# New tables for the order of every engine's steps and for the counts of zero products in an eight-layer graph and expert kernel

**Profile.** How to read it: one execution, slowest core, us unless ns; L and a number is a source line. 1 busy time by engine, 2 the same in 40 slices (tenths; PEclk the granted TensorE clock), 3 DMA queues, 4 the chain that set the end, 5 groups by cost and what they waited for, 6 DMA issues and landing times.

```text
span 474.9 us, 7565 instructions; the slowest of 8 cores (471.2 to 474.9 us)
## 1 busy us (share of the span) xinstructions
PE 438.1 (92%) x2380; PEld 306.1 (64%) x2380; DVE 338.7 (71%) x881; ACT 329.9 (69%) x636; POOL 161.0 (34%) x262
## 2 busy tenths in 40 slices
...
DMA packets 30680, 30.19 MB, mean 64 GB/s; under 512 B 5216, under 2 KB 20352, under 8 KB 30640
## 3 DMA queue, kind: packets, MB, share of 16 engines
...
## 4 chain that ended last, share of the span: by engine, by line
PE 72%; DVE 10%; ACT 9%; issue 4%; DMA 3%; SPq 1%; POOL 0%; DVEq 0%; ACTq 0%
PE bank L719 6%; PE bank L721 6%; PE bank L720 6%; PE bank L733 5%; PE bank L69 5%; PE bank L738 4%; PE bank L740 4%; PE bank L739 4%; PE bank L415 4%; PE bank L425 3%; DMA probT<-in_adj 3%; ACT score L236 2%; PE bank L384 2%; DVE m_scaled_y L635 2%; PE bank L433 2%
## 5 line engine op out<-in xcount | busy, mean ns | idle before, releaser
L647 DVE TENSOR_TENSOR hl<-m_h,hh 128x512 fp32r<-128x512 f32 x96 | 68.0, 720 | 40.4 <-ACT m_h L572 39.9
L572 ACT ACTIVATE m_h<-bank,m_b 128x512 f32<-128x512 f32 x112 | 77.2, 691 | 10.4 <-PE bank L723 10.3
L571 ACT ACTIVATE hh<-bank,m_b 128x512 fp32r<-128x512 f32 x96 | 66.9, 697 | 24.5 <-PE bank L721 14.6
L719 PE MATMUL bank<-m_xh,w1h 128*128 128x512 f32 x128 | 62.3, 486 | 2.4 <-ACT m_h L572 1.7
L69 PE MATMUL bank<-zero_tile 128*128 128x512 bf16 x176 | 51.6, 416 | 10.7 <-DVE g_z_least L303 3.4
L721 PE MATMUL bank<-m_xh,w1l 128*128 128x512 f32 x128 | 50.6, 395 | 0.0
L720 PE MATMUL bank<-m_xl,w1h 128*128 128x512 f32 x128 | 50.0, 391 | 0.0
L303 DVE CUSTOM_DVE_ANT_0 score<-bank,mask 128x512 f32<-128x512 f32 x56 | 38.4, 686 | 12.7 <-PE bank L384 12.4
L218 ACT COPY probT<-bank 128x512 f32<-128x512 f32 x56 | 32.7, 586 | 20.5 <-PE bank L415 20.4
L309 DVE SCALAR_TENSOR_TENSOR score<-score 128x512 f32<-128x512 f32 x56 | 40.1, 717 | 0.0
L738 PE MATMUL bank<-hh,w2h 128*128 128x512 f32 x96 | 39.0, 406 | 0.0
...
## 6 DMA issues: line engine op xcount, KB each, us to landing
...
```

What stands on the lines that cost most here:

```text
L571: nc.scalar.activation(hh[:, s % HR, :], ps(env.h_bank[use]), ACT.Gelu, bias=w.b1[l][:, g:g + 1])
L572: nc.scalar.activation(h[:, slot(l, b, g), :], ps(env.h_bank[use]), ACT.Gelu, bias=w.b1[l][:, g:g + 1]).then_inc(drained, 1)
L647: nc.vector.tensor_tensor(hl[:, s % HR, :], h[:, slot(l, b, g), :], hh[:, s % HR, :].bitcast(F32), ALU.subtract)\
L719: nc.tensor.matmul(ps(env.h_bank[use]), w.w1h[l][:, e, cols], xh[:, b, :], start=True, stop=False)
```

**Old kernel.**

- median of 3 runs: 477.73 us (476.31 to 478.66)
- the profiled execution: its own time, and the span of its slowest core (core 1): 476.67 us, 474.9 us
- spans of the eight cores: 471.2 to 474.9 us
- TensorE (PE) busy in the span: 438.1 us, 92%
- VectorE (DVE), ScalarE (ACT), GpSimd (POOL) busy: 338.7, 329.9, 161.0 us
- share of the chain that ended last: PE, DVE, ACT, issue: 72%, 10%, 9%, 4%

**Task.**

```python
x = x + _L0_gnn_ref(_layernorm(x), adj, nodemask, W, a)      # graph attention, 1 head
x = x + _L0_ffn_ref(_layernorm(x), ...)                       # mamba2 block, 4 chunks of 128
x = x + _L1_gnn_ref(_layernorm(x), adj, W, a)                 # graph attention, 1 head
x = x + _L1_ffn_ref(_layernorm(x), ...)                       # 8 experts, hidden 128, top 2
x = x + _L2_gnn_ref(_layernorm(x), adj, W, a)                 # graph attention, 1 head
x = x + _L2_ffn_ref(_layernorm(x), ...)                       # 8 experts, hidden 512, top 2
x = x + _L3_gnn_ref(_layernorm(x), adj, W, b, a)              # graph attention, 4 heads
x = x + _L3_ffn_ref(_layernorm(x), ...)                       # own norm, 8 experts, hidden 512, top 2

# graph attention
e = leaky_relu(f1[:, :, None] + f2[:, None, :])
attention = softmax(where(adj > 0, e, NEG_BIG), axis=2)
h_prime = einsum('bij,bjo->bio', attention, Wh)
# experts
for e in range(E):
    h = gelu(tokens @ w1[e] + b1[e])
    out = out + combine[:, e:e + 1] * (h @ w2[e] + b2[e])
```

**Change tried.** ORDER and FILL are replaced; no function, operation, wait or DMA is touched. Each engine has the same steps as before in another order. The zero products add up to 181: 19 in TRANS for the first graph layer (24 before), 14 for the second (13), 16 for the third (18), 20 for the fourth (20); 35 in Z (38), 33 in XT (30); 10 before the experts' transposes (7), 5 before the experts' choice (11); 29 in the mamba layer (15). The counts whole, and the lists where they differ most or are spoken of:

```diff
 
 FILL = {
-    "Z": [[8, 0], [10, 0], [9, 8], [0, 3]],
-    "XT": [[12, 4], [3, 0], [0, 1], [0, 10]],
-    "TRANS": [[[6, 0, 0, 2], [2, 2, 8, 4]], [[0, 3, 0, 2], [0, 3, 3, 2]], [[4, 2, 0, 0], [4, 3, 3, 2]], [[0, 0, 0, 0], [2, 3, 0, 0]]],
-    "experts XT": [[5, 0], [2, 0], [0, 0]],
-    "choice": [[4, 0], [6, 0], [1, 0]],
-    "state XT": [0, 1],
-    "conv": [1, 0],
-    "mix": [0, 0, 0, 1, 2, 2, 5, 1],
-    "gated": [0, 1, 0, 0, 0, 0, 1, 0],
+    "Z": [[3, 0], [12, 0], [8, 11], [0, 1]],
+    "XT": [[9, 5], [5, 1], [2, 0], [0, 11]],
+    "TRANS": [[[7, 0, 0, 1], [2, 2, 6, 1]], [[0, 5, 1, 1], [0, 3, 3, 1]], [[4, 7, 1, 2], [0, 2, 0, 0]], [[0, 0, 0, 0], [0, 2, 2, 1]]],
+    "experts XT": [[1, 9], [0, 0], [0, 0]],
+    "choice": [[3, 1], [1, 0], [0, 0]],
+    "state XT": [3, 1],
+    "conv": [2, 1],
+    "mix": [0, 1, 0, 0, 1, 2, 2, 7],
+    "gated": [0, 1, 3, 1, 2, 2, 0, 0],
 }
 
...
     "tensor": """
-        gnn 0 0 2, gnn set-up 0 0 0, gnn 0 0 4, gnn 0 1 2, gnn 0 0 7-8, gnn 0 1 4, gnn 0 0 9-10, gnn 0 1 7, gnn 0 0 11,
-        mamba set-up 0 0 1, gnn 0 1 8, gnn 0 0 12, gnn 0 1 9, gnn 0 0 13, gnn 0 1 10, gnn 0 0 14, gnn 0 1 11-13, mamba xT 0 0,
-        gnn 0 1 14, mamba dt 0 0, mamba conv 0 0, mamba sums 0 0, mamba conv 0 1-2, mamba z 0 0-1, gnn set-up 0 0 1,
-        mamba xT 1 0, mamba inputs 0 0, mamba dt 1 0, mamba conv 1 0, mamba carry 0 0, mamba mix 0 0, mamba inputs 0 1,
-        mamba conv 1 1, mamba project 0 0, mamba sums 1 0, mamba inputs 0 2, mamba mix 0 1, mamba conv 1 2, mamba square 0 0,
-        mamba carry 0 1, mamba z 1 0, mamba inputs 0 3, mamba mix 0 2, mamba project 0 1, mamba z 1 1, mamba carry 0 2,
-        mamba square 0 1, mamba inputs 1 0, mamba mix 0 3, mamba project 0 2, mamba square 0 2, mamba carry 1 0,
-        mamba inputs 1 1, mamba mix 1 0, mamba inputs 1 2, mamba project 0 3, mamba square 0 3, mamba carry 1 1, mamba mix 1 1,
-        mamba inputs 1 3, mamba project 1 0, mamba square 1 0, mamba mix 1 2, mamba project 1 1, mamba square 1 1,
...
+        gnn set-up 0 0 0, gnn 0 0 2, gnn 0 0 4, gnn 0 1 2, gnn 0 0 7-8, gnn 0 1 4, gnn 0 0 9-10, gnn 0 1 7, gnn 0 0 11,
+        gnn 0 1 8, gnn 0 0 12, gnn 0 1 9, gnn 0 0 13, gnn 0 1 10, gnn 0 0 14, gnn 0 1 11, mamba set-up 0 0 1, gnn 0 1 12-13,
+        mamba xT 0 0, gnn 0 1 14, mamba dt 0 0, mamba conv 0 0, mamba sums 0 0, mamba conv 0 1-2, mamba z 0 0-1,
+        gnn set-up 0 0 1, mamba xT 1 0, mamba inputs 0 0, mamba dt 1 0, mamba conv 1 0, mamba carry 0 0, mamba inputs 0 1,
+        mamba mix 0 0, mamba sums 1 0, mamba conv 1 1, mamba project 0 0, mamba square 0 0, mamba inputs 0 2, mamba carry 0 1,
+        mamba mix 0 1, mamba inputs 0 3, mamba conv 1 2, mamba project 0 1, mamba square 0 1, mamba z 1 0, mamba mix 0 2,
+        mamba z 1 1, mamba carry 0 2, mamba inputs 1 0, mamba project 0 2, mamba mix 0 3, mamba square 0 2, mamba inputs 1 1,
+        mamba carry 1 0, mamba mix 1 0, mamba project 0 3, mamba inputs 1 2, mamba square 0 3, mamba mix 1 1, mamba carry 1 1,
+        mamba inputs 1 3, mamba project 1 0, mamba square 1 0, mamba mix 1 2, mamba carry 1 2, mamba project 1 1,
+        mamba square 1 1, mamba mix 1 3, mamba project 1 2, mamba square 1 2, gnn 1 0 2, mamba project 1 3, mamba square 1 3,
         gnn 1 0 4, gnn 1 0 7-8, gnn 1 1 2, gnn 1 0 9, gnn 1 1 4, gnn 1 0 10-11, gnn 1 1 7-8, gnn 1 0 12, gnn 1 1 9, gnn 1 0 13,
...
-        moe 1 0 29-32, moe 1 1 3, moe 1 0 33-39, moe 1 1 6-8, moe 1 0 40, moe 1 1 9, moe 1 0 41-42, moe 1 1 10-12, moe 1 0 44,
-        moe 1 1 13-16, gnn 3 0 2, moe 1 1 17, gnn 3 0 4, moe 1 1 18-20, gnn 3 0 7, weights 2 0 0, moe 1 1 21, gnn 3 0 8,
-        moe 1 1 22, gnn 3 0 9, moe 1 1 23, weights 2 0 1, gnn 3 0 10, moe 1 1 24-28, gnn 3 0 11, moe 1 1 29-31, gnn 3 0 12,
-        moe 1 1 32-34, gnn 3 0 13, moe 1 1 35, gnn 3 0 14, moe 1 1 36, gnn 3 0 15, moe 1 1 37-38, weights 2 0 2, gnn 3 0 16,
...
+        moe 1 1 10-12, moe 1 0 44, moe 1 1 13-17, gnn 3 0 2, weights 2 0 0, gnn 3 0 4, moe 1 1 18-19, gnn 3 0 7, moe 1 1 20-21,
+        gnn 3 0 8, moe 1 1 22, gnn 3 0 9, moe 1 1 23, weights 2 0 1, moe 1 1 24, gnn 3 0 10, moe 1 1 25-30, gnn 3 0 11,
+        moe 1 1 31, gnn 3 0 12-13, moe 1 1 32, gnn 3 0 14, moe 1 1 33-36, gnn 3 0 15, moe 1 1 37-38, gnn 3 0 16, moe 1 1 39-42,
+        gnn 3 0 17, moe 1 1 44, gnn 3 0 18-19, weights 2 0 2-3, gnn 3 0 20, gnn 3 1 2, gnn 3 0 21, gnn 3 1 4, gnn 3 0 22-24,
...
     """,
     "scalar": """
-        gnn 0 0 3, gnn set-up 0 0 0, gnn 0 0 5, gnn 0 0 7, gnn 0 1 3, gnn 0 0 8, gnn 0 1 5, gnn 0 0 9, gnn 0 1 7, gnn 0 0 10,
...
-        moe 0 1 4, weights 1 0 0, moe 0 0 9-14, moe 0 1 7-9, weights 1 0 1, moe 0 1 10, weights 1 0 2, moe 0 1 11-13, gnn 2 0 3,
-        gnn 2 0 5, moe 0 1 14, gnn 2 0 7, weights 1 0 3, gnn 2 0 8-13, weights 1 0 4, gnn 2 1 3, weights 1 0 5, gnn 2 1 5,
-        weights 1 0 6, gnn 2 1 7, gnn 2 0 16, gnn 2 1 8-12, moe 1 0 2, gnn 2 1 13, moe 1 0 7-8, moe 1 0 4, moe 1 0 9-10,
...
+        gnn set-up 0 0 0, gnn 0 0 3, gnn 0 0 5, gnn 0 0 7, gnn 0 1 3, gnn 0 0 8, gnn 0 1 5, gnn 0 0 9, gnn 0 1 7, gnn 0 0 10-11,
+        gnn 0 1 8, mamba set-up 0 0 1, gnn 0 0 12, gnn 0 1 9, mamba set-up 0 0 3, gnn 0 0 13, mamba set-up 0 0 4, gnn 0 1 10,
...
+        weights 1 0 0, moe 0 0 9, weights 1 0 1, moe 0 0 10-12, weights 1 0 2-3, moe 0 0 13-14, weights 1 0 4-5, moe 0 1 7-10,
+        weights 1 0 6, moe 0 1 11-12, gnn 2 0 3, moe 0 1 13, gnn 2 0 5, moe 0 1 14, gnn 2 0 7-13, gnn 2 1 3, gnn 2 1 5,
+        gnn 2 0 16, gnn 2 1 7, weights 1 0 7, gnn 2 1 8-12, moe 1 0 2, gnn 2 1 13, moe 1 0 7-8, moe 1 0 4, moe 1 0 9-10,
...
     """,
...
-        gnn 0 1 16-17, mamba stats 1 0, mamba conv 0 0-2, mamba norm 1 0, mamba z 0 0, mamba split 1 0, mamba dt 1 0,
-        mamba z 0 1, mamba mix 0 0, mamba gate 0 0, mamba dt2 1 0, mamba mix 0 1, mamba carry 0 0, mamba sums 1 0,
-        mamba conv 1 0-1, mamba gate 0 1, mamba mix 0 2, mamba carry 0 1, mamba update 0 0, mamba conv 1 2, mamba gate 0 2,
-        mamba mix 0 3, mamba z 1 0, mamba carry 0 2, mamba update 0 1, mamba z 1 1, mamba sums2 1 0, mamba gate 0 3,
...
+        mamba split 0 0, mamba dt 0 0, gnn 0 1 15-16, mamba dt2 0 0, mamba sums 0 0, gnn 0 1 17, mamba stats 1 0, mamba conv 0 0,
+        mamba norm 1 0, mamba conv 0 1-2, mamba z 0 0-1, mamba split 1 0, mamba sums2 0 0, mamba dt 1 0, mamba mix 0 0,
+        mamba carry 0 0, mamba dt2 1 0, mamba sums 1 0, mamba gate 0 0, mamba mix 0 1-2, mamba conv 1 0-1, mamba gate 0 1,
+        mamba sums2 1 0, mamba update 0 0, mamba carry 0 1, mamba conv 1 2, mamba mix 0 3, mamba gate 0 2, mamba update 0 1,
...
     """,
     "gpsimd": """
         mamba set-up 0 0 0, gnn set-up 0 0 0, gnn 0 0 0, gnn 0 1 0, mamba set-up 0 0 2-5, mamba set-up 0 0 7-9, mamba rstd 0 0,
-        mamba set-up 0 0 10, mamba rstd 1 0, mamba inputs 0 0, mamba bias 0 0, mamba grow 0 1, mamba bias 1 0, mamba inputs 0 1,
-        mamba grow 0 2, mamba inputs 0 2, mamba rms 0 0, mamba grow 0 3, mamba inputs 0 3, mamba rms 0 1, mamba inputs 1 0,
+        mamba set-up 0 0 10, mamba rstd 1 0, mamba grow 0 1, mamba inputs 0 0, mamba bias 0 0, mamba grow 0 2, mamba bias 1 0,
+        mamba inputs 0 1, mamba rms 0 0, mamba inputs 0 2, mamba grow 0 3, mamba inputs 0 3, mamba rms 0 1, mamba inputs 1 0,
         mamba rms 0 2, mamba grow 1 1, mamba inputs 1 1, mamba rms 0 3, mamba grow 1 2, mamba inputs 1 2, mamba rms 1 0,
-        mamba grow 1 3, mamba rms 1 1, mamba inputs 1 3, gnn 1 0 0, mamba rms 1 2-3, gnn 1 1 0, gnn 1 0 17, moe 0 0 0, moe 0 0 2,
+        mamba grow 1 3, mamba inputs 1 3, mamba rms 1 1, gnn 1 0 0, mamba rms 1 2-3, gnn 1 1 0, gnn 1 0 17, moe 0 0 0, moe 0 0 2,
         gnn 1 1 17, moe 0 1 0, moe 0 1 2, weights 1 0 0, gnn 2 0 0, gnn 2 1 0, weights 1 0 1-2, moe 1 0 0, moe 1 1 0,
-        weights 1 0 3-7, gnn 3 0 0, gnn 3 0 6, weights 2 0 0-1, gnn 3 1 0, weights 2 0 2, gnn 3 1 6, gnn 3 0 34, moe 2 0 0-1,
-        weights 2 0 3-7, gnn 3 1 34, moe 2 1 0-1
+        weights 1 0 3-7, gnn 3 0 0, gnn 3 0 6, weights 2 0 0, gnn 3 1 0, gnn 3 1 6, weights 2 0 1, gnn 3 0 34, moe 2 0 0-1,
+        weights 2 0 2-5, gnn 3 1 34, weights 2 0 6, moe 2 1 0-1, weights 2 0 7
     """,
 }
```

More of the change, by code:

```diff
@@ L1738 @@
-        mamba carry 1 2, mamba mix 1 3, mamba project 1 2, mamba square 1 2, gnn 1 0 2, mamba project 1 3, mamba square 1 3,
-        gnn 1 0 4, gnn 1 0 7-8, gnn 1 1 2, gnn 1 0 9, gnn 1 1 4, gnn 1 0 10-11, gnn 1 1 7-8, gnn 1 0 12, gnn 1 1 9, gnn 1 0 13,
-        gnn 1 1 10, gnn 1 0 14, gnn 1 1 11-14, moe 0 0 2-3, moe 0 0 7, moe 0 0 6, moe 0 0 8-9, moe 0 1 2-3, moe 0 0 10,
-        moe 0 1 6, moe 0 0 11-14, moe 0 1 7, moe 0 0 15-16, moe 0 1 8-9, moe 0 0 18, moe 0 1 10-13, gnn 2 0 2, moe 0 1 14,
@@ L1742 @@
-        gnn 2 0 4, moe 0 1 15-16, gnn 2 0 7-8, moe 0 1 18, gnn 2 0 9-13, gnn 2 1 2, gnn 2 0 14, gnn 2 1 4, gnn 2 1 7-12,
-        moe 1 0 2, gnn 2 1 13, moe 1 0 7, moe 1 0 3, moe 1 0 8, gnn 2 1 14, moe 1 0 9-10, moe 1 0 6, moe 1 0 11-28, moe 1 1 2,
```

(72 more changed lines are left out.)

23 lines of the change are left out of this document (20 added, 3 removed).

**Outcome.** The edit saved 0.83% of the run time.

| | before | after |
|---|---|---|
| median of 7 runs each | 478.66 us | 473.31 us (471.8 to 474.48) |
| ratio | | 0.9917, 95% interval 0.9896 to 0.9939 |
| profiled execution: own time; span of its slowest core | 476.67; 474.9 us | 473.03; 471.3 us |
| TensorE (PE) busy; zero products | 438.1 us; 176 | 434.1 us; 181 |

Some executions of the kernel before were disturbed by a slower clock on a die; the ratio leaves them out. The change makes the kernel 0.8% faster, about 4 us.

The account below looks back on a forecast made before the run. TensorE was taken to set the end, with 81.2 us without real work outside two full stretches to shorten. 8 us found again, less 2.1 and about 3 us, nets 3 us: 477.7 - 3 = 474.7 us, 8 in 10 between 469 and 481.

Parts of the forecast that it names:

- The two full stretches of the hidden-512 experts can win almost nothing: 211 to 318 and 360 to 468 us: TensorE busy 104.30 of 107 and 104.97 of 108 us, so almost no gain.
- The gain comes from 81 us of idle time and zero products, a tenth of it: Outside the two full stretches: of 50.0 us zero products plus 31.2 us idle, one tenth, 8 us, is found again.
- 2.1 us lost to five added zero products: Whole kernel: zero products go from 176 to 181, at 416 ns each 2.1 us more if none hides in a wait.
- 3 us lost where real waits differ from those the orders were made for: No one place named: about 3 us lost where real waits differ from those the orders were made for.
- The strongest rival, 14 added products in the mamba layer at 5.8 us: Mamba layer: 14 products behind ready tiles cost 5.8 us, nothing comes back, kernel takes 483.5 us; chance of slower 0.25.

**Why the prediction was right, and which of its steps were not.**

**The main cause.** The new orders make TensorE wait less, and one new count keeps its clock up in a gap that these orders open. Neither works alone: the new orders with the old counts took 1.0002 of the kernel before, the new counts on the old orders 1.0061, both together 0.9917. What the orders gain is clearest around the four-head layer: the real work between 264.5 and 400 us takes 135.6 us on every core before and 133.4 or 133.5 us with the new orders and old counts. What the gap takes away again is the clock's. With nine zero products added to the new orders at one place, ahead of the transposes of graph 1's normed rows in the experts with hidden 128, and every other count old, the kernel took 0.9892; with these nine removed from the changed kernel, 0.9984. In the gap TensorE idles 3.3 us for VectorE's normed rows, the granted clock stands at 0.50 from some point of that wait on, on all eight cores, for 3.4 to 10.2 us, and the expert products behind it average 852 ns (core 5 of the changed kernel without the nine) instead of about 600. With the nine the idle time is 1.3 us and the clock stays at 1.00. The cores show it one by one: the same stretch of real work, from 124.6 to 157.0 us, takes 31.5 us on all cores with the nine, and without them 32.8 to 33.0 us where the clock was at half for 3.4 us, 34.8 where for 6.8, and 35.2 to 36.1 where for 10.2.

The Trainium skill (TensorE: Matmul & The Clock Gate, "Terms") puts the penalty of a throttled clock at about the throttled time multiplied by the share of the rate that is lost. By that rule falls of 3.4, 6.8 and 10.2 us cost an estimated 1.7, 3.4 and 5.1 us; the trace agrees roughly, with 1.3 to 1.5, 3.3 and 3.7 to 4.6 us.

**The forecast time and direction: right.** Forecast were 474.7 us, faster by 3 us; it measured 473.31 us, inside the range of 469 to 481 us, and a ratio of 0.9917, which is 4 us. That the size came out is partly luck, as the terms below show.

**"The two full stretches of the hidden-512 experts can win almost nothing": mostly right.** The stretch from 211 to 318 us and the last experts are where TensorE was busy 97%. On the cores' median the first gave about 1 us, at its end, where the four-head layer begins to mix in, and the last experts gave nothing after 400 us.

**"The gain comes from 81 us of idle time and zero products, a tenth of it": the size was a guess, and its place was not named.** With the tables cut in two in the middle of the first hidden-512 experts, the new early part alone took 0.9939 and the new late part alone 0.9943 of the kernel before. On the cores' median 2.3 of 3.9 us came around the four-head layer, in fewer waits for ScalarE (TensorE's idle time ahead of four lines fell from 9.0 to 6.8 us from 290 to 380 us), and 1.1 us at the passage into the second pair's experts (those with hidden 128). There the clock is the smaller part: before the change five of eight cores fell to half rate for 3.4 us, as core 1 in the row below, and after it none did, but the cores without a fall took 32.4 or 32.5 us for what those with one took 32.7 to 32.9 for, and the changed kernel takes 31.5 us on all.

```profile
136.00:140.00 4.00, 3.87 (x11) 1.76 (x12) 2.88 (x18) 2.17 (x3) 1.21 (x2) 0.57 0.00 0
```

**"2.1 us lost to five added zero products": wrong step.** It prices a zero product at 0.416 us, the mean duration of one, and takes it to be worth nothing but that. The price is too high: zero products in a row overlap and start 0.216 us apart, so nine take 2.11 us (eight starts and one duration of 0.38), and one ahead of a ready product holds it up by 0.22 us; five are 1.1 us. And the worth is missing: the nine that mattered took 2.11 us of a wait that was there anyway, cost nothing, and saved about 4.5 us through the clock (478.1 us without and 473.59 us with them on the new orders). The prediction had the columns with the granted clock at hand (0.90 from 70 to 106 us on the slowest core) and no term for it; that fall, 10.2 us long, cost this core about 3 us (37.1 us for the real work from 90 to 124.6 us, against 34.1 to 34.3 on cores without it) and is gone in the changed kernel. The sum came out right by luck, since this omission was covered by the rough tenth.

**"3 us lost where real waits differ from those the orders were made for": not shown.** From 98.9 us on the changed kernel gains or holds in each of the seven parts into which I cut the rest; at the end of the mamba layer it is 0.4 us behind. A loss inside a part that the same part makes up for would not be seen.

**The strongest rival, 14 added products in the mamba layer at 5.8 us: did not happen.** With the new orders and counts the layer's end moved by 0.4 us. With the old orders and the same counts about 1.9 us were lost between 50 and 99 us, so the price depends on the order that they stand in. At 0.22 us each, 14 would cost 3.0 us even with none in a wait.

**The slowest core.** The time is the maximum of eight cores. Averaged over the timed executions, the median core of the changed kernel spans 469.1 us and its slowest 471.5. With the new orders, the old counts and the nine, the median core spans 470.8 us, 1.6 us more, and yet the slowest 471.8: all its cores have a mean clock of 0.994 or more, where the slowest clock of a core in the changed kernel is 0.974 to 0.984 in each execution. In its trace five cores fall near 195 us and three near 340 us. The falls near 195 us come with the new counts (each of the four kernels that have them there shows them, the four others none); for those near 340 us it is not shown what brings them, since the kernel with the new tables in its last part alone has none. The other counts thus make most cores faster and the slowest hardly at all; the two effects were not measured apart.
